# Moving one elementwise product of a state-space layer from GpSimd to VectorE

## The chip, the cores and the metric

The program runs on one core of one Trainium2 chip. The metric is the device time of the whole program in microseconds. Three runs of the kernel before took 3733.84, 3740.05 and 3741.89 us, so their median is 3740.05 us.

## The reference

The reference is a stack of four mixed layers on a tensor of 8 sequences of 512 tokens with 128 features (4096 tokens in all). The change touches the two selective state-space ("Mamba") parts, in layers 1 and 3. Cut to what matters, each computes

```
delta = softplus(dt @ dt_w + dt_b)              # 128 x 512 values per half and sequence
u     = delta * xc                              # xc: the convolved, SiLU'd input
h_t   = exp(delta_t * A) * h_{t-1} + u_t * B_t  # 16 states, scanned over the 512 tokens
y     = sum over states of h_t * C_t,  then (y + xc * D) * silu(z) @ w_out
```

Layer 1 does this forwards and backwards over each sequence with 256 inner features (two halves of 128 partitions), layer 3 forwards only with 128 inner features (one half). Beside it layer 1 runs its expert network, and layer 3 runs a small MLP with two layer norms. The product `u = delta * xc` is the step that the change moves.

## The kernel before

Everything of a layer lies in SBUF. The class `Mamba` works in units: one unit is one sequence in one direction. Layer 1 has 16 units of two halves (h0, h1), layer 3 has 8 units of one half. A unit has three parts.

- The front prepares a unit while the unit before is still being scanned. TensorE convolves the input (L1166), ScalarE applies SiLU (L1271), TensorE projects (L1184) and computes dt (L1194). ScalarE makes the parts of softplus in the buffer `mamba_work` (L1291, L1295, L1298, L1302), VectorE adds them to `mamba_delta` (L1364, "the softplus"), and GpSimd multiplies `mamba_delta` by `mamba_x` into `mamba_work` (L1420, "the product"). SyncE then copies delta and the product out into `mamba_delta_wide` and `mamba_u_wide` (L1449, four transfers for each half and tensor), after the last readers of the unit before are done with those.
- The scans: 8 turns of one item per half. For each item ScalarE makes the decays (L1316), VectorE makes the inputs in PSUM ("the fill", L1376, which reads PSUM and `mamba_u_wide`), VectorE scans 1024 columns (L1388), GpSimd multiplies the state by C (L1430), and TensorE sums over states (L1239). Layer 1 has 16 items a unit, layer 3 has 8.
- The back: VectorE adds the skip term (L1399) and gates (L1405), and TensorE projects back (L1252).

One pair of steps outside that chain is of use later. L1357 is the last step by which VectorE splits B and C into bfloat16 parts. It reads two SBUF tensors. L1940, L1942 and L1946 are comparisons and a product of the expert network's lists that also read only SBUF.

The order on each engine is written out beforehand. Every part of a unit is a generator that yields a planned time, in turns of 8.3 (layer 1, `PLAN1`) or 4.4 (layer 3, `PLAN3`), and `merged` interleaves the generators of an engine by those times. The times only sort instructions; on the chip each instruction starts when its engine comes to it and its semaphores are there. In the order of before, the product stands on GpSimd's queue at the softplus's planned time plus 0.8.

## Time and profile before

| | before |
|---|---|
| median of 3 runs | 3740.05 us |
| time of the profiled execution | 3740.05 us |
| its span | 3738.7 us |
| TensorE busy | 2974.0 us (80%) |
| VectorE busy | 2485.9 us (66%) |
| ScalarE busy | 2008.0 us (54%) |
| GpSimd busy | 1629.9 us (44%) |
| mean granted TensorE clock | 0.866 of full speed |

The profile describes one execution. In its rows PE is TensorE, DVE is VectorE, ACT is ScalarE, POOL is GpSimd and SP is SyncE. L1364 is a line of the kernel. Busy time is summed over instructions. The layer-1 stage with its scans runs from about 740 to 2036 us of the span, the layer-3 one from about 2300 to 2703 us.

### The profile page before, as it was taken

How to read it: one execution, taken by the hardware profiler on the slowest of the kernel's cores; microseconds unless marked ns; L12 is line 12 of the kernel's file. 1: busy time of each engine (PE TensorE's matmuls, PEld its weight loads, DVE VectorE, ACT ScalarE, POOL GpSimd, SP SyncE). 2: the span in 40 equal slices, each digit the busy share in tenths (PEclk: the TensorE clock that was granted, in tenths of full speed). 3: DMA queues.
4: the chain of work that ended last, by engine and by line, in shares of the span. 5: the costliest groups of instructions: out<-in, count | busy, mean ns of one | idle time of the engine just before them, and what ended most of it. 6: DMA issues, size and time to landing. Idle time of an engine off the chain costs nothing.

```text
span 3738.7 us, 42422 instructions
## 1 busy us (share of the span) xinstructions
PE 2974.0 (80%) x15618; PEld 1357.8 (36%) x15618; DVE 2485.9 (66%) x2851; ACT 2008.0 (54%) x3613; POOL 1629.9 (44%) x1005
## 2 busy tenths in 40 slices
PE   5799988955577788878785888888868888888876
PEld 2233333421222323222222643333335555555544
DVE  3887834369988887888786333777645665666553
ACT  1465651144467667767674221766535656556643
POOL 2211101124666776776766002555544444444341
PEclk7899998966778887788886998899889999999998
DMA  3222100111112111211122000100000000000000
GB/s 82 46 44 53 29 2 0 48 51 24 35 35 57 40 40 32 58 38 37 35 49 87 18 0 0 34 23 23 12 20 11 21 11 21 21 11 21 11 20 23
DMA packets 79738, 114.43 MB, mean 31 GB/s; under 512 B 16270, under 2 KB 49422, under 8 KB 78106
## 3 DMA queue, kind: packets, MB, share of 16 engines
q1 hardware_dynamic: 68268, 103.06, 11.4%
q0 software_dynamic: 11264, 8.66, 1.7%
q8 instruction: 124, 2.03, 0.2%
q14 instruction: 82, 0.67, 0.1%
HBM read 37.70 MB, written 17.33 MB: 15 GB/s over the span
## 4 chain that ended last, share of the span: by engine, by line
PE 47%; DVE 21%; ACT 14%; POOL 7%; issue 7%; DMA 2%; SPq 1%; POOLq 0%; DVEq 0%; ACTq 0%
DVE layer_mamba_state L1388 6%; PE psum L1166 4%; PE psum L1239 4%; ACT layer_mamba_decay L1316 3%; DVE psum L1376 3%; PE psum L2662 3%; PE psum L826 2%; PE psum L2219 2%; PE psum L958 2%; PE psum L2733 2%; DVE layer_peak L767 2%; POOL layer_qk L3054 2%; DVE layer_v_between L2946 2%; PE psum L2693 2%; ACT L1316 1%
## 5 line engine op out<-in xcount | busy, mean ns | idle before, releaser
L1430 POOL TENSOR_TENSOR layer_mamba_state<-layer_mamba_state,layer_mamba_c 128x1024 f32<-128x1024 f32 x320 | 784.0, 2467 | 352.7 <-DVE layer_mamba_state L1388 347.1
L1388 DVE TENSOR_TENSOR_SCAN layer_mamba_state<-layer_mamba_decay,psum 128x1024 f32<-128x1024 f32 x320 | 731.4, 2286 | 42.1 <-ACT layer_mamba_decay L1316 10.7
L1239 PE MATMUL psum<-layer_mamba_state,two_to_one 128*64 128x512 f32 x1280 | 425.6, 755 | 97.1 <-DVE layer_mamba_x L1405 80.6
L1316 ACT ACTIVATE layer_mamba_decay<-layer_mamba_delta_wide,layer_weights 128x511 f32<-128x511 f32 x640 | 416.1, 711 | 58.6 <-DMA layer_mamba_delta_wide<-layer_mamba_delta 29.0
L1376 DVE TENSOR_TENSOR psum<-psum,layer_mamba_u_wide 128x1024 f32<-128x1024 f32 x320 | 393.3, 1229 | 44.3 <-PE psum L1200 18.8
L767 DVE TENSOR_REDUCE layer_peak<-psum 128x2 f32<-128x1024 f32 x256 | 308.5, 1222 | 100.4 <-PE psum L738 96.0
L839 ACT ACTIVATE layer_exps<-psum 128x1024 f32<-128x1024 f32 x256 | 256.0, 1023 | 152.4 <-PE psum L806 152.4
L2853 ACT ACTIVATE layer_p<-psum,layer_stats 128x128 f32<-128x128 f32 x512 | 180.9, 369 | 137.5 <-DVE layer_stats L2975 137.2
L3059 POOL TENSOR_TENSOR layer_p<-layer_p,layer_stats 128x512 f32<-128x512 f32 x128 | 132.5, 1040 | 254.9 <-DVE layer_stats L2982 254.6
L3046 POOL TENSOR_TENSOR layer_qk<-layer_qk,layer_v_between 128x1024 f32<-128x1024 f32 x64 | 150.5, 2352 | 193.6 <-DVE layer_v_between L2946 191.7
L1326 ACT ACTIVATE layer_mamba_c<-psum 128x512 f32<-128x512 f32 x192 | 113.0, 588 | 190.0 <-PE psum L1200 189.6
L1200 PE MATMUL psum<-layer_mamba_bc,layer_mamba_pick 96*128 96x512 bf16 x384 | 155.2, 431 | 49.5 <-DVE psum L1376 34.2
L1239 PEld LDWEIGHTS psum<-layer_mamba_state,two_to_one 128*64 128x64 f32 x1280 | 76.0, 158 | 303.2 <-issue 243.2
L536 POOL TENSOR_TENSOR layer_gated<-layer_gated,attn 128x512 f32<-128x512 f32 x16 | 20.2, 1265 | 377.7 <-ACT layer_gated L531 377.7
L738 PE MATMUL psum<-layer_k_rows,layer_q_rows 48*128 48x512 bf16 x512 | 105.9, 415 | 71.6 <-DMA layer_k_rows<-qk_dram 32.6
L2975 DVE TENSOR_REDUCE layer_stats<-psum 128x4 f32<-128x512 f32 x128 | 87.6, 684 | 110.0 <-PE psum L2693 107.8
L2662 PE MATMUL psum<-layer_weights,layer_shifted 128*128 128x512 f32 x256 | 147.4, 705 | 16.4 <-DVE layer_shifted L2930 16.4
L2817 ACT ACTIVATE layer_v_between<-psum 128x512 f32<-128x512 f32 x128 | 75.3, 598 | 132.7 <-PE psum L2662 125.6
L3054 POOL TENSOR_TENSOR layer_qk<-layer_qk,layer_scale 128x1024 f32<-128x1024 f32 x64 | 120.3, 1901 | 47.6 <-DVE layer_scale L2962 47.6
L826 PE MATMUL psum<-layer_exps,layer_values 128*32 128x512 f32 x1024 | 139.0, 618 | 1.5 <-ACT layer_exps L839 0.9
L2693 PE MATMUL psum<-layer_qk 64*64 64x128 f32 (+1 forms) x2048 | 133.9, 270 | 0.0
L342 POOL CAST layer_peak_parts<-layer_less_peak 16x512 bf16<-16x512 f32 x8 | 4.8, 600 | 289.5 <-ACT layer_less_peak L756 289.5
(366 smaller groups left out, 6092.7 us busy)
## 6 DMA issues: line engine op xcount, KB each, us to landing
layer_mamba_delta_wide<-layer_mamba_delta SPq DMA_DIRECT2D x160, 128.0 KB, 2.3
layer_mamba_u_wide<-layer_mamba_work SPq DMA_DIRECT2D x160, 128.0 KB, 2.4
layer_v_between<-layer_v SPq DMA_DIRECT2D x16, 512.0 KB, 4.3
qk_dram<-layer_qk_parts SPq DMA_DIRECT2D x16, 384.0 KB, 3.0
layer_q_rows<-qk_dram SPq DMA_DIRECT2D x96, 64.0 KB
layer_k_rows<-qk_dram SPq DMA_DIRECT2D x96, 64.0 KB
layer_v_between<-layer_v SPq DMA_DIRECT2D x16, 384.0 KB, 5.6
layer_weights<-weights_dram SPq DMA_DIRECT2D x1, 4147.0 KB, 18.7
```

Source lines behind the costliest of these rows:

```text
L767: dve.tensor_reduce(self.peak[s][:, block, 2 * g:2 * g + 2], c.psum[:, at:at + 2, :], AX.X, ALU.max).then_inc(self.maxed, 1)
L826: m = pe.matmul(c.psum[32 * i:32 * i + 32, 6, :], values[:, block, head, :], self.exps[(2 * turn + half) % 4][:, j, :], start=block == 0, ...
L839: act.activation(self.exps[i % 4][:, :, :], c.psum[:, at:at + 2, :], ACT.Exp, scale=1.0 / float(np.sqrt(np.float32(DIM0)))).then_inc(self. ...
L1239: e = pe.matmul(c.psum[j * HALF:(j + 1) * HALF, self.sum_banks[h], :], c.two_to_one[:, :], self.state[i % len(self.state)][:, j, :], start ...
L1316: e = act.activation(decay[:, j, 1:SEQ], self.delta_wide[h][:, j, 1:SEQ], ACT.Exp, scale=rates[:, rate:rate + 1])
L1376: dve.tensor_tensor(self.fill, self.both(self.bank(("b", turn))), self.u_wide[h][:, :, :], ALU.mult).then_inc(self.filled, 1)
L1388: dve.tensor_tensor_scan(state, decay, self.fill.rearrange("p j t -> p (j t)"), 0.0, ALU.mult, ALU.add).then_inc(self.scanned, 1)
L1430: pool.tensor_tensor(state, state, self.both(self.c_wide[turn % self.C_BUFFERS][:, :]), ALU.mult).then_inc(self.multiplied, 1)
L2662: pe.matmul(c.psum[:, at, :], block, w[f"w{'qk'[which]}{d}"], start=True, stop=True).then_inc(self.heads_made[s], 1)
L2693: e = pe.matmul(c.psum[rows, at, i * P + gap:(i + 1) * P], q[rows, i, queries], k[rows, i, keys], start=False, stop=i == PAIRS3 - 1)
L2853: e = act.activation(p[:, i, :], scores[:, i, :], ACT.Exp, bias=stats[:, 0, i:i + 1], accum_out=stats[:, 1, i:i + 1])
L3054: pool.tensor_tensor(rows, rows, inverse, ALU.mult).then_inc(self.scaled[s], 1)
```

## The change

The product leaves GpSimd and is issued by VectorE, directly behind the softplus whose output it reads; it waits on the softplus's own semaphore. Nothing else is edited: the two semaphore lines only name `u_made` at another place. There are 16 x 2 + 8 x 1 = 40 such products. `pool_inputs` goes, so GpSimd has only its products with C (and what the layers merge in).

```
--- before.py
+++ after.py
@@ -1088,10 +1088,11 @@
         self.exp_made, self.log_made = sem("exp_made"), sem("log_made")
         self.decayed, self.c_copied, self.out_made = sem("decayed"), sem("c_copied"), sem("out_made")
 
-        self.split_made, self.bc_split, self.softplus = (sem(n) for n in ("split_made", "bc_split", "softplus"))
+        self.split_made, self.bc_split, self.softplus, self.u_made = (
+            sem(n) for n in ("split_made", "bc_split", "softplus", "u_made"))
         self.filled, self.scanned, self.y_made, self.y_gated = (sem(n) for n in ("filled", "scanned", "y_made", "y_gated"))
 
-        self.set_up, self.multiplied, self.u_made = sem("set_up"), sem("multiplied"), sem("u_made")
+        self.set_up, self.multiplied = sem("set_up"), sem("multiplied")
 
         self.delta_ready, self.u_ready = ([sem(f"{n}{h}") for h in H] for n in ("delta_ready", "u_ready"))
         self.pool_setup()
@@ -1362,6 +1363,8 @@
                 hold.wait_ge(self.relu_made, u * H + h + 1)
                 hold.wait_ge(self.log_made, u * H + h + 1)
                 dve.tensor_tensor(delta, self.bank(("dt", u, h)), self.work[h][:, :], ALU.add).then_inc(self.softplus, 1)
+                hold.wait_ge(self.softplus, u * H + h + 1)
+                dve.tensor_tensor(self.work[h][:, :], delta, self.x[slot][h][:, :], ALU.mult).then_inc(self.u_made, 1)
 
     def both(self, row):
         return row.rearrange("p (o t) -> p o t", o=1).broadcast_to([P, 2, SEQ])
@@ -1408,19 +1411,6 @@
 
 
     def pool(self):
-        return merged(self.pool_products(), self.pool_inputs())
-
-    def pool_inputs(self):
-        pool, hold, H = self.c.pool, self.c.pool_hold, self.halves
-        for u in range(self.units):
-            for h in range(H):
-                yield self.plan.front(u, self.plan.u[h]) + 0.8
-                hold.wait_ge(self.softplus, u * H + h + 1)
-                hold.wait_ge(self.x_made, u * H + h + 1)
-                pool.tensor_tensor(self.work[h][:, :], self.delta[h][:, :], self.x[u % 2][h][:, :], ALU.mult).then_inc(
-                    self.u_made, 1)
-
-    def pool_products(self):
         pool, hold = self.c.pool, self.c.pool_hold
         for turn, h, i, now in self.items(self.plan.multiply):
             yield now
```

The orders of TensorE, ScalarE and SyncE are the same before and after. In the changed kernel the line numbers are other: the softplus is L1365, the product L1367, the fill L1379, the scan L1391, and GpSimd's product with C is L1420.

VectorE in layer 1, ninth unit, before (softplus of h0 and h1 and the scans around them, which this list calls SCALAR_TENSOR_TENSOR; `mamba_work` and `mamba_delta` are the buffers above):

```order
L1388 SCALAR_TENSOR_TENSOR layer_mamba_state<-layer_mamba_decay,psum 128x1024
L1376 TENSOR_TENSOR psum<-psum,layer_mamba_u_wide 128x1024
L1364 TENSOR_TENSOR layer_mamba_delta<-psum,layer_mamba_work 128x512
L1388 SCALAR_TENSOR_TENSOR layer_mamba_state<-layer_mamba_decay,psum 128x1024
L1364 TENSOR_TENSOR layer_mamba_delta<-psum,layer_mamba_work 128x512
L1376 TENSOR_TENSOR psum<-psum,layer_mamba_u_wide 128x1024
L1388 SCALAR_TENSOR_TENSOR layer_mamba_state<-layer_mamba_decay,psum 128x1024
```

and the same place after:

```order
L1379 TENSOR_TENSOR psum<-psum,layer_mamba_u_wide 128x1024
L1365 TENSOR_TENSOR layer_mamba_delta<-psum,layer_mamba_work 128x512
L1367 TENSOR_TENSOR layer_mamba_work<-layer_mamba_delta,layer_mamba_x 128x512
L1391 SCALAR_TENSOR_TENSOR layer_mamba_state<-layer_mamba_decay,psum 128x1024
L1365 TENSOR_TENSOR layer_mamba_delta<-psum,layer_mamba_work 128x512
L1367 TENSOR_TENSOR layer_mamba_work<-layer_mamba_delta,layer_mamba_x 128x512
L1379 TENSOR_TENSOR psum<-psum,layer_mamba_u_wide 128x1024
L1391 SCALAR_TENSOR_TENSOR layer_mamba_state<-layer_mamba_decay,psum 128x1024
```

Each half's softplus now has its product right behind it, so h0's product stands ahead of a scan, and h1's product ahead of a fill.

GpSimd at the same place, before:

```order
L1430 TENSOR_TENSOR layer_mamba_state<-layer_mamba_state,layer_mamba_c 128x1024
L2003 DMA ffn_rows<-layer_given,layer_list 4096x128
L1430 TENSOR_TENSOR layer_mamba_state<-layer_mamba_state,layer_mamba_c 128x1024 x5
L1420 TENSOR_TENSOR layer_mamba_work<-layer_mamba_delta,layer_mamba_x 128x512 x2
L1430 TENSOR_TENSOR layer_mamba_state<-layer_mamba_state,layer_mamba_c 128x1024 x2
L1989 DMA layer_fetched_rows<-xn_rows,layer_list 128x136
```

and after:

```order
L1420 TENSOR_TENSOR layer_mamba_state<-layer_mamba_state,layer_mamba_c 128x1024
L1993 DMA ffn_rows<-layer_given,layer_list 4096x128
L1420 TENSOR_TENSOR layer_mamba_state<-layer_mamba_state,layer_mamba_c 128x1024 x7
L1979 DMA layer_fetched_rows<-xn_rows,layer_list 128x136
L1420 TENSOR_TENSOR layer_mamba_state<-layer_mamba_state,layer_mamba_c 128x1024 x2
```

The two products (L1420 before) are gone. The five products with C ahead of them and the two behind are now seven in a row, so the one that belongs to the scan between the two softpluses has nothing ahead of it but the scan itself.

## Rows read from the trace of the kernel before

**Rows 1.** The page, busy time by engine.

```profile
PE 2974.0 (80%) x15618; PEld 1357.8 (36%) x15618; DVE 2485.9 (66%) x2851; ACT 2008.0 (54%) x3613; POOL 1629.9 (44%) x1005
```

**Rows 2.** Groups by line: busy us, mean ns, idle before and releaser.

```profile
L1388 DVE TENSOR_TENSOR_SCAN layer_mamba_state<-layer_mamba_decay,psum 128x1024 f32<-128x1024 f32 x320 | 731.4, 2286 | 42.1 <-ACT layer_mamba_decay L1316 10.7 <-DVE psum L1376 0.5
L1364 DVE TENSOR_TENSOR layer_mamba_delta<-psum,layer_mamba_work 128x512 f32<-128x512 f32 x40 | 27.1, 681 | 33.7 <-ACT layer_mamba_work L1302 33.6
L1430 POOL TENSOR_TENSOR layer_mamba_state<-layer_mamba_state,layer_mamba_c 128x1024 f32<-128x1024 f32 x320 | 784.0, 2467 | 352.7 <-DVE layer_mamba_state L1388 347.1 <-ACT layer_mamba_c L1326 4.5
L1420 POOL TENSOR_TENSOR layer_mamba_work<-layer_mamba_delta,layer_mamba_x 128x512 f32<-128x512 f32 x40 | 51.5, 1292 | 84.8 <-DVE layer_mamba_delta L1364 84.7
```

**Rows 3.** Chain that ended last, one unit of layer 1: start, us, what.

```profile
1378.98 2.28 DVE layer_mamba_state L1388
...
1387.58 1.91 PE psum L1166 x4
...
1396.31 0.69 ACT layer_mamba_x L1271
...
1421.04 1.15 ACT layer_mamba_work L1302 x2
```

**Rows 4.** Timeline of VectorE, ninth unit: start, us, engine, line, idle before.

```profile
1415.05 2.29 DVE L1388 TENSOR_TENSOR_SCAN layer_mamba_state<-layer_mamba_decay,psum 128x1024 f32<-128x1024 f32 x1
...
1421.80 0.69 DVE L1364 TENSOR_TENSOR layer_mamba_delta<-psum,layer_mamba_work 128x512 f32<-128x512 f32 x1 [3.13 <-ACT layer_mamba_work L1302]
1422.41 2.28 DVE L1388 TENSOR_TENSOR_SCAN layer_mamba_state<-layer_mamba_decay,psum 128x1024 f32<-128x1024 f32 x1
1424.60 0.67 DVE L1364 TENSOR_TENSOR layer_mamba_delta<-psum,layer_mamba_work 128x512 f32<-128x512 f32 x1
1425.19 1.22 DVE L1376 TENSOR_TENSOR psum<-psum,layer_mamba_u_wide 128x1024 f32<-128x1024 f32 x1
```

**Rows 5.** Timeline of GpSimd in the same stretch.

```profile
1417.41 2.36 POOL L1430 TENSOR_TENSOR layer_mamba_state<-layer_mamba_state,layer_mamba_c 128x1024 f32<-128x1024 f32 x1 [1.27 <-DVE layer_mamba_state L1388]
1422.57 1.26 POOL L1420 TENSOR_TENSOR layer_mamba_work<-layer_mamba_delta,layer_mamba_x 128x512 f32<-128x512 f32 x1 [2.80 <-DVE layer_mamba_delta L1364]
1425.35 1.27 POOL L1420 TENSOR_TENSOR layer_mamba_work<-layer_mamba_delta,layer_mamba_x 128x512 f32<-128x512 f32 x1 [1.51 <-DVE layer_mamba_delta L1364]
```

**Rows 6.** Timelines of VectorE and GpSimd, around L1357.

```profile
1410.65 0.68 DVE L1357 TENSOR_TENSOR layer_mamba_bc<-layer_mamba_proj,layer_mamba_bc 32x512 bf16<-32x512 f32 x1
1338.97 1.30 DVE L1357 TENSOR_TENSOR layer_mamba_bc<-layer_mamba_proj,layer_mamba_bc 32x512 bf16<-32x512 f32 x1
1336.81 2.91 POOL L1430 TENSOR_TENSOR layer_mamba_state<-layer_mamba_state,layer_mamba_c 128x1024 f32<-128x1024 f32 x1
```

**Rows 7.** Timelines of VectorE and GpSimd, around L1942.

```profile
922.62 3.37 DVE L1942 TENSOR_TENSOR layer_in_place<-layer_spot,layer_weights 128x1024 bf16<-128x1024 f32 x1
921.73 3.18 POOL L1430 TENSOR_TENSOR layer_mamba_state<-layer_mamba_state,layer_mamba_c 128x1024 f32<-128x1024 f32 x1 [2.64 <-DVE layer_mamba_state L1388]
```

**Rows 8.** Timelines of GpSimd and VectorE, eighth unit.

```profile
1348.22 4.65 POOL L1430 TENSOR_TENSOR layer_mamba_state<-layer_mamba_state,layer_mamba_c 128x1024 f32<-128x1024 f32 x2
1350.13 0.69 DVE L1364 TENSOR_TENSOR layer_mamba_delta<-psum,layer_mamba_work 128x512 f32<-128x512 f32 x1 [2.51 <-ACT layer_mamba_work L1302]
```

**Rows 9.** Timelines of VectorE, GpSimd and TensorE, a unit of layer 3.

```profile
2415.26 0.68 DVE L1364 TENSOR_TENSOR layer_mamba_delta<-psum,layer_mamba_work 128x512 f32<-128x512 f32 x1
2414.91 2.36 POOL L1430 TENSOR_TENSOR layer_mamba_state<-layer_mamba_state,layer_mamba_c 128x1024 f32<-128x1024 f32 x1 [0.60 <-DVE layer_mamba_state L1388]
2421.63 1.98 PE L2494 MATMUL psum<-layer_mlp_normed,layer_weights 128*128 128x512 f32 x4 [1.35 <-ACT layer_mlp_normed L2405]
2426.70 1.98 PE L2494 MATMUL psum<-layer_mlp_normed,layer_weights 128*128 128x512 f32 x4 [0.64 <-ACT layer_hidden L2518]
```

**Rows 10.** Waits over the span: who for whom, us in total, times, longest.

```profile
SPq L1449 <- POOL layer_mamba_work L1420: 1.5, 2, 1.2
```

**Rows 11.** Chain that ended last, in the fourteenth unit of layer 1.

```profile
1801.15 2.23 POOL layer_mamba_work L1420 x2
```

## The prediction

> **What bounds the kernel now.** I read the busy times first. TensorE is at 80%, VectorE at 66%, GpSimd at 44% [rows 1], so no engine is the bound over the whole span. The chain of waits says where it passes in the two scan stages. In a typical unit of layer 1 it follows VectorE's scans, goes over to TensorE's convolution of the next unit, to ScalarE's SiLU and on to its last softplus part L1302 [rows 3]. After that it is VectorE's again. From one unit's softplus of h0 to the next one's are 1421.80 - 1350.13 = 71.7 us [rows 4, 8]. VectorE's idle before the softplus (3.13 us) ends with ScalarE's L1302 [rows 4]; behind the softplus it runs without a gap. So the unit is a ring: VectorE's dense stretch from the softplus to the gate starts the front of the next unit, and that front ends in the next softplus. The idle time ahead of the softplus is no reserve, because what ends it was itself started by VectorE. Both moved products land at the start of the dense stretch. GpSimd follows behind: its products with C waited 347.1 us for VectorE's scans [rows 2], and it begins one 0.07 us after a scan's end (1415.05 + 2.29 = 1417.34, then 1417.41) [rows 4, 5].
>
> **What the change takes away.** GpSimd loses 40 products of 1.29 us mean, 51.5 us [rows 2]. On the path this is worth next to nothing. The sends of u stand behind the four or eight sends of delta on SyncE, and in the whole span SyncE waited for the product only twice, 1.5 us in all [rows 10]. I take the gain only where GpSimd itself is on the chain, as in the fourteenth unit [rows 11]: 2.2 us there and some 1 us elsewhere, 3 us together, between 0 and 10.
>
> **What it adds, without contention.** The product has two SBUF inputs and 512 columns. The nearest row of that kind is L1357, 0.68 us for 512 columns [rows 6]. It waits for the softplus to finish (0.69 us, while the next instruction now starts 0.61 us after it, 1421.80 to 1422.41 [rows 4]), so the next instruction moves by about 0.08 + 0.68 = 0.75 us for each product. In layer 1 the first unit has slack, as its first scan waits for transfers. The 15 other units pay 2 x 0.75 = 1.5 us, 22.5 us together. In layer 3 seven units pay 0.75, of which TensorE's wait of 0.64 us [rows 9] absorbs most: 1 us. That makes about 24 us with nothing else in play.
>
> The Trainium skill ("GPSIMD Engine Reference", Key points) says that VectorE is about twice as fast for elementwise work, and the rows agree, 0.68 against 1.26 us. By that rule alone the move is a good trade. It prices the engines as though each ran alone and off the path, and would give no more than the 24 us above.
>
> **What it adds with contention.** L1357 reads two SBUF tensors, as the product will. With GpSimd idle it takes 0.68 us. At 1338.97 it took 1.30: a GpSimd product with C was running from 1336.81 to 1339.72, and L1357 ended at 1340.27, 0.55 us after that [rows 6]. L1942 shows the same on 1024 columns: it began at 922.62, GpSimd's product ended at 924.91, and L1942 ended at 925.99 after 3.37 us [rows 7]. So a VectorE instruction with two SBUF inputs stands still while a GpSimd product runs, and then does its own 0.55 us (512 columns). The softplus, fill and scan have one SBUF input or an input in PSUM; the scan takes 2.28 to 2.29 us always [rows 2, 4].
>
> The Trainium skill ("SBUF — State Buffer", Who interferes with whom) has this as a rule: a VectorE instruction with two SBUF inputs and a GpSimd one that reads SBUF exclude each other for a whole instruction, and the later one waits. The trace agrees (1.30 against 0.68). It speaks against the change, and the sum below is what it comes to here.
>
> Now the place in the order. *h0, ninth unit:* softplus 1421.80 to 1422.49, product ready at 1422.54. GpSimd had been idle since 1417.41 + 2.36 = 1419.77 [rows 5]. No conflict: +0.75 us. *h1:* the scan between the softpluses ends at T. GpSimd starts its product with C at T + 0.07, as nothing stands ahead of it any more, and runs 2.36 us, to T + 2.43. The softplus of h1 runs from T - 0.1 to T + 0.57, the product is ready at T + 0.62 and finds GpSimd running. It ends at T + 2.43 + 0.55 = T + 2.98, and the fill behind it starts at about T + 2.9 instead of T + 0.5 (1425.19 against 1424.69): +2.4 us. A typical unit of layer 1 so gets 0.75 + 2.4 = 3.2 us longer. In before GpSimd's products h0 and h1 delayed that product with C, so this clash is made by the change.
>
> Nine units have GpSimd idle at h0 in this way: 9 x 3.2 = 29 us. In six others GpSimd still works off products with C when h0's product is ready. In the eighth unit two of them run from 1348.22 to 1352.87 [rows 8]; softplus h0 ends at 1350.82, the product would end at 1352.87 + 0.55, so h0 costs 2.6 us and the unit 5.0. For the six I take 3.7 us each between 3.2 and 5.0: 22 us. Layer 1: 29 + 22 = 51, less the 3 us gained on GpSimd = 48 us.
>
> Layer 3 has one product a unit. At 2415.26 + 0.68 = 2415.94 the softplus is done, while GpSimd's product with C runs to 2414.91 + 2.36 = 2417.27 [rows 9]. The moved product ends at 2417.82, and the fill starts 1.9 us later than it did. This goes on to the norm step behind the next scan and to TensorE's L2494, whose wait at 2421.63 was for that norm. TensorE has 0.64 us of idle before the second L2494 [rows 9], so 1.25 us are left. Five units look so (6 us); in two later ones GpSimd starts 0.2 us behind the softplus and the cost is 2.4, of which I let 2 through (4 us). Layer 3: 10 us, between 1 and 16.
>
> The wait added (product on softplus) is on VectorE's own last instruction. Behind it stand the fills and scans, for which GpSimd and TensorE wait; they are the path already counted. SyncE's sends of u also wait for the fills of the unit before, which move along with VectorE, so the first fill of the next unit keeps its distance.
>
> **The sum.** 48 + 10 = 58 us. The profiled execution took 3740.05 us, with 3738.7 of span and 1.35 around it, and it is the median run itself. 3740 + 58 = 3798 us, +1.6%.
>
> **The rivals.**
> *No contention for this product* (it is f32 throughout, L1357 mixes types): 3740 + 24 = 3764 us. For it: only rows with a bfloat16 output show the stall. Against it: L1357 and L1942 differ in kind and behave alike. Chance 0.14.
> *More contention:* VectorE falls behind in the queue for SBUF, most products stand through a whole GpSimd product. Then h0 costs 3 us like h1: 15 x 5.4 = 81, and 16 in layer 3, 3740 + 97 = 3837 us. For it: the eighth unit. Against it: GpSimd is idle at h0 in nine units. Chance 0.10.
> *The idle takes it up:* the 3.13 us before each softplus [rows 4] were a reserve and the dense stretch may end later unpunished. Then nothing changes, 3740 us. Against it: rows 3 show the ring. Chance 0.05.
> *GpSimd is the true bound* (the other side): its products with C hold the sums, so each product taken away gives 1.29 us back while VectorE's delay hides under the sums. It decides if GpSimd is behind the scans at the unit's end. It would give 30 x 1.29 = 39 us, 3701 us. For it: rows 11. Against it: the 347 us that GpSimd waited for scans [rows 2]. Chance 0.03.
> The forecast has 0.68.
>
> **The numbers.** Predicted 3798 us. The range reaches down to the lock-free case, 3762, since it holds 0.14, and up to 3828, where half of the more-contention case is in. A difference under about 0.2% (7.5 us) can't be told from none. The two rivals that are not slower have 0.08; shares of the others that end there are small. Faster 0.03, same 0.04, slower 0.93.
>
> **What would show it.** Right: the product's row on VectorE, 40 times, with a minimum of 0.68 us and a mean near 1.75 (nine of 0.68, six of 2.2, fifteen of 2.35, seven of 1.9, three of 0.7); in layer 1 h1's row some 2.4 us long with GpSimd's product running through its start, h0's mostly 0.68; units of about 75 us where they were 71.7; VectorE's idle before the softplus still near 3 us. Wrong: all 40 rows at 0.7 us (no contention), unit length unchanged (reserve), or h1's product ahead of GpSimd's.

## The result, and the profile after

The changed kernel takes 3800.7 us in the median of four runs (3797.5 to 3813.8), the kernel before 3737.0 us in four runs beside it (3733.4 to 3741.9). The ratio is 1.0169, 95% interval [1.0154, 1.0184]: 63 us slower. The forecast was 3798 us, +58. The profiled execution spans 3802.1 us.

The page of the changed kernel, busy time by engine; it answers to [rows 1]:

```profile
PE 2981.2 (78%) x15540; PEld 1359.6 (36%) x15618; DVE 2549.9 (67%) x2891; ACT 2010.8 (53%) x3613; POOL 1582.8 (42%) x965
```

The groups by line of the changed kernel, which answer to [rows 2]: busy time, mean ns, idle before and what ended it. The first row is of the page, the others are of the stretch with layers 1 to 3 (740 to 2850 us).

```profile
L1420 POOL TENSOR_TENSOR layer_mamba_state<-layer_mamba_state,layer_mamba_c 128x1024 f32<-128x1024 f32 x320 | 780.8, 2450 | 521.0 <-DVE layer_mamba_state L1391 515.2
L1367 DVE TENSOR_TENSOR layer_mamba_work<-layer_mamba_delta,layer_mamba_x 128x512 f32<-128x512 f32 x40 | 69.0, 1724 | 1.4
L1365 DVE TENSOR_TENSOR layer_mamba_delta<-psum,layer_mamba_work 128x512 f32<-128x512 f32 x40 | 27.2, 680 | 35.8 <-ACT layer_mamba_work L1303 35.8
```

GpSimd has lost 47 us of work and waits 168 us more for VectorE's scans (515.2 against 347.1); before, it also waited 84.7 us for the softplus, and that wait is gone. VectorE has gained 64 us: 69.0 us of products, while its other instructions are 5 us shorter in sum. The idle ahead of the softplus is as long as before (35.8 us against 33.6), as it would be if it is no reserve.

The product's row has a mean of 1.72 us, where 0.69 is its own work. One line over the span, then VectorE and GpSimd in the ninth unit, to be held against [rows 4, 5]. (Columns: minimum, median and maximum in ns; then start, us, engine, line, idle before.)

```profile
L1367 DVE TENSOR_TENSOR layer_mamba_work<-layer_mamba_delta,layer_mamba_x x40: 691/1836/5191, 775.9 to 2709.5; 128x512 f32<-128x512 f32 x40
...
1440.44 0.69 DVE L1365 TENSOR_TENSOR layer_mamba_delta<-psum,layer_mamba_work 128x512 f32<-128x512 f32 x1 [3.55 <-ACT layer_mamba_work L1303]
1441.17 0.69 DVE L1367 TENSOR_TENSOR layer_mamba_work<-layer_mamba_delta,layer_mamba_x 128x512 f32<-128x512 f32 x1
1441.78 2.28 DVE L1391 TENSOR_TENSOR_SCAN layer_mamba_state<-layer_mamba_decay,psum 128x1024 f32<-128x1024 f32 x1
1443.97 0.66 DVE L1365 TENSOR_TENSOR layer_mamba_delta<-psum,layer_mamba_work 128x512 f32<-128x512 f32 x1
1444.67 2.42 DVE L1367 TENSOR_TENSOR layer_mamba_work<-layer_mamba_delta,layer_mamba_x 128x512 f32<-128x512 f32 x1
1447.02 1.22 DVE L1379 TENSOR_TENSOR psum<-psum,layer_mamba_u_wide 128x1024 f32<-128x1024 f32 x1
...
1435.63 2.37 POOL L1420 TENSOR_TENSOR layer_mamba_state<-layer_mamba_state,layer_mamba_c 128x1024 f32<-128x1024 f32 x1 [1.26 <-DVE layer_mamba_state L1391]
1444.20 2.35 POOL L1420 TENSOR_TENSOR layer_mamba_state<-layer_mamba_state,layer_mamba_c 128x1024 f32<-128x1024 f32 x1 [6.20 <-DVE layer_mamba_state L1391]
```

h0's product meets an idle GpSimd and takes 0.69 us. h1's is ready at 1444.67 and finds GpSimd's product with C, which began 0.14 us behind the scan (1441.78 + 2.28 = 1444.06) and ends at 1446.55. VectorE's product ends 0.54 us after that. The fill starts 3.05 us behind the start of h1's softplus, where it was 0.59 before.

The eighth unit, where GpSimd still works off two products with C at h0, answers to [rows 8]:

```profile
1363.42 2.38 DVE L1367 TENSOR_TENSOR layer_mamba_work<-layer_mamba_delta,layer_mamba_x 128x512 f32<-128x512 f32 x1
1365.73 2.27 DVE L1391 TENSOR_TENSOR_SCAN layer_mamba_state<-layer_mamba_decay,psum 128x1024 f32<-128x1024 f32 x1
...
1360.60 4.65 POOL L1420 TENSOR_TENSOR layer_mamba_state<-layer_mamba_state,layer_mamba_c 128x1024 f32<-128x1024 f32 x2
```

GpSimd's pair ends at 1365.25 and the product 0.55 us later.

Whole units, from one softplus of h0 to the next, give the sum. Columns: us, busy time and instructions of each engine, granted clock, DMA share, GB/s. Before: the eighth and ninth unit, and the fifth one of layer 3.

```profile
1350.13:1421.80 71.67, 55.92 (x168) 18.78 (x168) 61.57 (x41) 53.89 (x77) 52.20 (x27) 0.83 0.20 44
1421.80:1498.80 77.00, 61.94 (x204) 25.84 (x204) 62.16 (x43) 53.88 (x77) 58.53 (x33) 0.81 0.20 40
2511.24:2559.18 47.94, 42.20 (x143) 18.07 (x143) 34.85 (x28) 32.33 (x51) 25.84 (x15) 0.93 0.10 23
```

After, the same units:

```profile
1362.69:1440.44 77.75, 58.89 (x168) 19.62 (x168) 66.38 (x43) 54.00 (x77) 49.87 (x25) 0.79 0.18 40
1440.44:1517.50 77.06, 60.88 (x204) 25.23 (x204) 65.28 (x44) 53.88 (x77) 56.03 (x31) 0.83 0.20 40
2558.95:2610.17 51.22, 44.26 (x145) 18.44 (x143) 36.59 (x29) 32.66 (x52) 24.63 (x14) 0.87 0.09 21
```

VectorE's work grew by 4.8, 3.1 and 1.7 us in these three units, the units by 6.1, 0.1 and 3.3. So a unit doesn't grow by what VectorE gained. What moves with it is TensorE, at the same number of matmuls in layer 1: it is busy 3.0 us longer in the eighth unit, 1.1 us shorter in the ninth and 2.1 us longer in layer 3, and the granted clock moves the other way each time (0.83 to 0.79, 0.81 to 0.83, 0.93 to 0.87).

Fifteen of layer 1's sixteen units, from the first softplus of h0 to the sixteenth, before and after:

```profile
776.50:1939.92 1163.42, 854.57 (x2742) 308.81 (x2742) 999.63 (x797) 764.26 (x1096) 774.47 (x397) 0.79 0.18 40
775.15:1979.15 1204.00, 865.67 (x2742) 310.88 (x2742) 1047.05 (x826) 764.81 (x1096) 739.04 (x367) 0.78 0.18 39
```

The thirty products in that stretch take 51.3 us, VectorE's work grows by 47.4 and the time by 40.6. Over the seven units of layer 3 (first softplus to eighth) it grows by another 20.2, from 310.2 to 330.4 us, and some 4 us more come behind the last softplus. The forecast had 48 and 10.

Where the 3.3 us of layer 3 come from is seen on TensorE. Start, us, engine, line, idle before. Before:

```profile
2516.90 1.98 PE L2494 MATMUL psum<-layer_mlp_normed,layer_weights 128*128 128x512 f32 x4 [1.76 <-ACT layer_mlp_normed L2405]
2518.72 0.38 PE L1200 MATMUL psum<-layer_mamba_bc,layer_mamba_pick 96*128 96x512 bf16 x1
2519.03 1.08 PE L1239 MATMUL psum<-layer_mamba_state,two_to_one 128*64 128x512 f32 x4
...
2522.17 1.98 PE L2494 MATMUL psum<-layer_mlp_normed,layer_weights 128*128 128x512 f32 x4 [0.85 <-ACT layer_hidden L2518]
```

After, the same matmuls; ahead of them the product on VectorE, and behind them the granted clock (last but two) of 4 us each:

```profile
2559.67 1.84 DVE L1367 TENSOR_TENSOR layer_mamba_work<-layer_mamba_delta,layer_mamba_x 128x512 f32<-128x512 f32 x1
...
2566.48 3.78 PE L2484 MATMUL psum<-layer_mlp_normed,layer_weights 128*128 128x512 f32 x4 [4.12 <-ACT layer_mlp_normed L2395]
2570.06 0.63 PE L1201 MATMUL psum<-layer_mamba_bc,layer_mamba_pick 96*128 96x512 bf16 x1
2570.62 1.59 PE L1240 MATMUL psum<-layer_mamba_state,two_to_one 128*64 128x512 f32 x4
...
2573.26 1.88 PE L2484 MATMUL psum<-layer_mlp_normed,layer_weights 128*128 128x512 f32 x4
...
2558.95:2562.95 4.00, 3.31 (x21) 1.86 (x19) 3.86 (x5) 3.97 (x6) 2.00 (x1) 1.00 0.00 0
2562.95:2566.95 4.00, 0.47 (x1) 0.47 (x2) 3.87 (x4) 1.10 (x4) 0.29 (x1) 0.74 0.56 131
2566.95:2570.95 4.00, 4.00 (x7) 1.14 (x8) 2.29 (x1) 2.55 (x4) 4.00 (x3) 0.50 0.56 131
```

The delayed norm step leaves TensorE idle for 4.12 us instead of 1.76. After that idle time the four matmuls run at a granted clock of 0.50, the level of 1.2 GHz, and take 3.78 us instead of 1.98. The Trainium skill ("TensorE: Matmul & The Clock Gate", What's actually happening) says that TensorE loses its full clock when it idles and gets it back after a spell of dense work. The trace agrees: 1.98 us behind the idle time of 1.76 us, 3.78 us behind the one of 4.12.

Against the unit's softplus, the first L2494 (now L2484) starts 1.87 us later than before (7.53 instead of 5.66 us behind it). The slower matmuls behind it then add 1.80 us, 0.25 us (L1201) and 0.51 us (L1240). The 0.85 us of idle ahead of the second L2494 are used up, and that one starts 3.4 us later.

### The profile page after: what moved, and what is told of

Same layout as the page of the kernel before. It is cut to its first block, busy times and chain, and to the rows that moved or that the text cites. A ratio compares the mean times of both kernels' runs of the same rounds, so it can differ in the third digit from the quotient of the medians.

```text
span 3802.1 us, 42304 instructions
## 1 busy us (share of the span) xinstructions
PE 2981.2 (78%) x15540; PEld 1359.6 (36%) x15618; DVE 2549.9 (67%) x2891; ACT 2010.8 (53%) x3613; POOL 1582.8 (42%) x965
## 4 chain that ended last, share of the span: by engine, by line
PE 45%; DVE 27%; ACT 12%; issue 7%; POOL 5%; DMA 1%; SPq 0%; POOLq 0%; DVEq 0%; ACTq 0%
DVE layer_mamba_state L1391 9%; DVE psum L1379 4%; PE psum L1167 4%; PE psum L1240 3%; PE psum L2652 3%; PE psum L826 2%; ACT layer_mamba_decay L1317 2%; PE psum L2209 2%; PE psum L958 2%; PE psum L2723 2%; PE psum L2683 2%; POOL layer_qk L3044 2%; DVE layer_peak L767 2%; DVE layer_v_between L2936 1%; PE psum L1253 1%
## 5 line engine op out<-in xcount | busy, mean ns | idle before, releaser
L1420 POOL TENSOR_TENSOR layer_mamba_state<-layer_mamba_state,layer_mamba_c 128x1024 f32<-128x1024 f32 x320 | 780.8, 2450 | 521.0 <-DVE layer_mamba_state L1391 515.2
L1391 DVE TENSOR_TENSOR_SCAN layer_mamba_state<-layer_mamba_decay,psum 128x1024 f32<-128x1024 f32 x320 | 731.3, 2285 | 41.7 <-ACT layer_mamba_decay L1317 10.3
L1240 PE MATMUL psum<-layer_mamba_state,two_to_one 128*64 128x512 f32 x1280 | 439.2, 778 | 97.4 <-DVE layer_mamba_x L1408 86.8
L1379 DVE TENSOR_TENSOR psum<-psum,layer_mamba_u_wide 128x1024 f32<-128x1024 f32 x320 | 393.1, 1228 | 40.9 <-PE psum L1201 18.8
L1201 PE MATMUL psum<-layer_mamba_bc,layer_mamba_pick 96*128 96x512 bf16 x384 | 158.5, 437 | 80.8 <-DVE psum L1379 67.0
L1240 PEld LDWEIGHTS psum<-layer_mamba_state,two_to_one 128*64 128x64 f32 x1280 | 77.6, 161 | 310.1 <-issue 258.1
L1201 PEld LDWEIGHTS psum<-layer_mamba_bc,layer_mamba_pick 96*128 96x128 bf16 x384 | 36.1, 104 | 289.3 <-issue 160.1
```

The costliest lines, as they stand in the source:

```text
L1201: return self.c.pe.matmul(self.c.psum[:, at, :], self.pick[:, row // 2, :], self.bc[slot][:, :], start=True, stop=True)
L1240: e = pe.matmul(c.psum[j * HALF:(j + 1) * HALF, self.sum_banks[h], :], c.two_to_one[:, :], self.state[i % len(self.state)][:, j, :], start ...
L1379: dve.tensor_tensor(self.fill, self.both(self.bank(("b", turn))), self.u_wide[h][:, :, :], ALU.mult).then_inc(self.filled, 1)
L1391: dve.tensor_tensor_scan(state, decay, self.fill.rearrange("p j t -> p (j t)"), 0.0, ALU.mult, ALU.add).then_inc(self.scanned, 1)
L1420: pool.tensor_tensor(state, state, self.both(self.c_wide[turn % self.C_BUFFERS][:, :]), ALU.mult).then_inc(self.multiplied, 1)
```

## The experiments

Two theories. One: the loss is VectorE's time, most of it the time that its product, with two SBUF inputs, stands still behind a GpSimd instruction (the contention). The other: it is TensorE's clock, or GpSimd's order, and the contention is a bystander. Each expectation below states its own theory A and rival B, and the letters change their meaning from one run to the next. All ratios are to the kernel before, run on the same chip beside them.

### The product without its second SBUF input

```diff
-                dve.tensor_tensor(self.work[h][:, :], delta, self.x[slot][h][:, :], ALU.mult)
+                dve.tensor_tensor(self.work[h][:, :], self.bank(("dt", u, h)), self.x[slot][h][:, :], ALU.mult)
```

(The bank is also held until the product is done. u lacks the logarithm's part here.)

> The changed kernel, with the product at the same place in VectorE's order and of the same size, but its first input is the softplus's PSUM bank and not the delta tile in SBUF, so it has one SBUF input. (u then lacks the logarithm part of the softplus.) Theory A, the product's price is mostly standing still behind GpSimd's products with C: every one of the 40 rows is near 0.7 us, the h1 clash is gone, and the kernel is 20 to 28 us slower than before instead of 64. Rival B, the price is the place on VectorE's critical stretch, whatever the operands: the rows still average 1.7 us or the units still grow by 3 us, and the kernel stays 55 to 65 us slower than before. The side question: TensorE's granted clock in layer 3's units, 0.93 before and 0.87 after. If it fell because TensorE waited longer for the late norm step, it is back at 0.92 or more here.

Measured: 3761.5 against 3732.4 us, ratio 1.0079 [1.0056, 1.0103], +29 us. The product's row over the span:

```profile
L1367 DVE TENSOR_TENSOR layer_mamba_work<-psum,layer_mamba_x x40: 691/691/692, 777.2 to 2671.2; 128x512 f32<-128x512 f32 x40
```

All forty rows are at 0.69 us, in the same place of the order and beside the same GpSimd products. So the wait belongs to the second SBUF input, and with it go 0.0090 of the ratio, 34 of 63 us (23 to 44 by the intervals). GpSimd's order is that of the changed kernel here, so it can account for no more than a part of the 29 us that are left; 40 products of 0.69 us are 27.6 us by themselves. The 24 us worked out for no contention stand against these 29, just above the 20 to 28 expected.

The side question came out half. In layer 3's third and sixth unit the clock is at 0.92 and 0.93, about as before, but in the fourth and fifth it is at 0.89 and 0.87. There TensorE waited 2.5 and 3.0 us for the norm step, and the four matmuls behind took 2.9 and 3.4 us. A delay of 0.7 us on VectorE can already cost clock.

### The product behind the next scan

```diff
...
+            for h in range(H):
+                yield plan.front(u, plan.u[h]) + late[h]
+                hold.wait_ge(self.softplus, u * H + h + 1)
+                dve.tensor_tensor(self.work[h][:, :], self.delta[h][:, :], self.x[u % 2][h][:, :], ALU.mult).then_inc(self.u_made, 1)
```

(In place of the product in the front; late is 0.1 and 2.3 us for h0 and h1 in layer 1, 2.42 in layer 3.)

> The changed kernel with each product moved on VectorE from directly behind its softplus to directly behind the next scan, all values computed. There the product is at VectorE's head about 0.1 us before GpSimd can begin its product with C for that scan. Theory A (whoever comes first has the second input to itself): the rows are 0.6 to 0.7 us, GpSimd's product with C behind them shows some 0.5 us more, and the kernel is 20 to 28 us slower than before, like the version with the PSUM input. Rival B (GpSimd always wins, or the stall has to do with the instruction and not with what runs on GpSimd): rows near 2.4 us in all 40 places and a time 65 us or more above before.

Measured: 3756.2 us, ratio 1.0069 [1.0052, 1.0086], +26 us. The product's row over the span, and one place on VectorE and GpSimd:

```profile
L1374 DVE TENSOR_TENSOR layer_mamba_work<-layer_mamba_delta,layer_mamba_x x40: 665/668/3957, 776.3 to 2671.9; 128x512 f32<-128x512 f32 x40
...
1430.81 2.28 DVE L1398 TENSOR_TENSOR_SCAN layer_mamba_state<-layer_mamba_decay,psum 128x1024 f32<-128x1024 f32 x1
1433.01 0.67 DVE L1374 TENSOR_TENSOR layer_mamba_work<-layer_mamba_delta,layer_mamba_x 128x512 f32<-128x512 f32 x1
...
1433.23 2.66 POOL L1427 TENSOR_TENSOR layer_mamba_state<-layer_mamba_state,layer_mamba_c 128x1024 f32<-128x1024 f32 x1 [5.47 <-DVE layer_mamba_state L1398]
```

Both inputs are in SBUF again, but now VectorE is first: its product starts at 1433.01, GpSimd's at 1433.23, and GpSimd's shows 2.66 us instead of 2.36 (+0.3, where 0.5 was expected). The one that comes second pays. The same operation at the same count costs 26 us here and 63 in the changed kernel; what the move changes is its place and, with it, who is first. In three of the forty rows GpSimd was already at work, and they take 0.93, 3.20 and 3.96 us.

### The product taken away altogether

```diff
-        return merged(self.pool_products(), self.pool_inputs())
+        return self.pool_products()
```

(The kernel before, with u not computed; SyncE's sends of it wait for the softplus instead.)

> The kernel before with the product taken off GpSimd and put nowhere (the transfers of u carry what the logarithm step left, so u is not computed). It measures what GpSimd's relief is worth by itself. My theory: between 0 and 5 us faster than before, since SyncE waited for the product 1.5 us in all. Rival (GpSimd is the bound of the scan stages): 30 x 1.29 = 39 us faster.

Measured: 3726.3 us, ratio 0.9989 [0.9979, 0.9998], -4 us. GpSimd's products with C over the span:

```profile
L1430 POOL TENSOR_TENSOR layer_mamba_state<-layer_mamba_state,layer_mamba_c 128x1024 f32<-128x1024 f32 x320 | 781.1, 2451 | 467.9 <-DVE layer_mamba_state L1388 460.9 <-ACT layer_mamba_c L1326 5.8
```

The 51.5 us of products taken off GpSimd, and most of the 84.7 us that it waited for the softplus ahead of them, turn up in its wait for VectorE's scans (347.1 to 460.9, +113.8). This is the rival "GpSimd is the true bound" by itself: it would have given 39 us and gives 4 (1 to 8 by the interval). In the trace the stretch from the first to the sixteenth softplus of h0 is as long as before, 1163.1 against 1163.4 us.

### Extra matmuls in TensorE's wait of layer 3

```diff
-                hold.wait_ge(self.second.done, b + 1)
...
+                for _ in range(3 if f == 0 else 0):
+                    pe.matmul(c.psum[:, at, :], c.ident[:, :], w["w1"][:, :], start=True, stop=True)
+                hold.wait_ge(self.second.done, b + 1)
```

(The changed kernel, with three more matmuls a unit whose results are overwritten.)

> The changed kernel with three matmuls of 512 columns more on TensorE ahead of the first MLP matmul in each of layer 3's eight units, where TensorE waits 4.1 us in the changed kernel; they write a bank that the real matmul overwrites. Theory A, layer 3 lost 20 us and not the 13 us that its products took because TensorE's clock falls to 1.2 GHz in that wait and the matmuls behind it take 3.8 us instead of 2.0: the granted clock of a unit of layer 3 returns from 0.87 to 0.92 or more, and the kernel is 7 to 13 us faster than the changed one. Rival B, the clock is a bystander and the order of the norm and MLP steps costs the rest: the same time as the changed kernel or up to 6 us slower.

Measured: 3780.8 us, ratio 1.0133 [1.0104, 1.0163]. Against the changed kernel's 1.0169 that is 13 us less by the ratios. The two intervals overlap, but the traces say the same: the seven units of layer 3 take 317.8 us instead of 330.4, and layer 1 is as in the changed kernel (1204.2 against 1204.0 us). TensorE, in the unit shown above:

```profile
2553.43 2.84 PE L2484 MATMUL psum<-layer_weights,ident 128*128 128x512 f32 x6
2557.21 1.98 PE L2486 MATMUL psum<-layer_mlp_normed,layer_weights 128*128 128x512 f32 x4 [0.94 <-ACT layer_mlp_normed L2395]
2559.34 1.08 PE L1240 MATMUL psum<-layer_mamba_state,two_to_one 128*64 128x512 f32 x4
```

The wait is filled, and the matmuls behind are back at 1.98 and 1.08 us. VectorE's rows haven't changed: its product still takes 1.83 to 1.84 us, but from one softplus to the next there are 48.7 us (2549.68 to 2598.38) instead of 51.2. The granted clock of such a unit is back at 0.92. Of the 3.3 us that it grew, 0.8 is left, which is nearer to the 1.25 that the prediction had after TensorE's idle time. All seven units together are 7.6 us longer than before, where the prediction had 10 for layer 3. So with the clock held up, the prediction's account of layer 3 comes out.

### Layer 1 alone, layer 3 alone

```diff
-                hold.wait_ge(self.softplus, u * H + h + 1)
-                dve.tensor_tensor(self.work[h][:, :], delta, self.x[slot][h][:, :], ALU.mult).then_inc(self.u_made, 1)
+                if H == 2:
+                    hold.wait_ge(self.softplus, u * H + h + 1)
+                    dve.tensor_tensor(self.work[h][:, :], delta, self.x[slot][h][:, :], ALU.mult).then_inc(self.u_of[h], 1)
```

(Layer 1 alone; for layer 3 alone the condition is H == 1. The other products stay on GpSimd, as before, with a semaphore for each half.)

> The product is on VectorE in layer 1 alone (32 products) and stays on GpSimd in layer 3 (8). From the two traces the shift between before and after is 40 us at the end of layer 1 and 20 us more in layer 3. If the two layers' costs are independent: 38 to 43 us slower than before. By the prediction's sum it would be 48. Rival (the delay of layer 1 is what makes layer 3 lose): the whole 60 us.

> The product is on VectorE in layer 3 alone. Independent costs: 18 to 24 us slower than before, granted clock of a unit of layer 3 0.87. By the prediction's sum it would be 10. Rival (layer 3 loses only behind a late layer 1): 0 to 5 us.

Measured: layer 1 alone 3776.5 against 3730.8 us, ratio 1.0121 [1.0102, 1.0140], +45 us (38 to 52); layer 3 alone 3756.8 us, 1.0075 [1.0052, 1.0098], +28 us (19 to 37). The first interval holds the prediction's 48, the 38 to 43 expected and the 40 of the traces. The second is almost three times the prediction's 10 and lies above the 18 to 24 expected, though its interval reaches down to them; in its trace the seven units of layer 3 grow by 19.6 us, as in the changed kernel. The fifth unit of layer 3, in the kernel with the change in layer 3 alone:

```profile
2510.56:2561.83 51.27, 44.37 (x144) 18.45 (x144) 36.60 (x29) 32.70 (x52) 24.61 (x14) 0.87 0.09 21
```

It is the unit of the changed kernel again (51.22 us, clock 0.87), so the loss in layer 3 is made there and not carried over from layer 1. The two parts add to 73 against 63 for the whole; with intervals of 7 and 9 us to either side that is no contradiction.

### The first half alone

```diff
+                if H == 2 and h == 0:
+                    hold.wait_ge(self.softplus, u * H + h + 1)
+                    dve.tensor_tensor(self.work[h][:, :], delta, self.x[slot][h][:, :], ALU.mult).then_inc(self.u_of[h], 1)
```

> In layer 1 h0's product is on VectorE and h1's is back on GpSimd at its old place; layer 3 as before. Theory A (h1's product costs because it meets GpSimd's product with C, h0's mostly does not): 15 x 0.75 and some stalls in the units where GpSimd is behind, 11 to 18 us slower than before, so a third of layer 1's cost with half of its products. Rival B (each product costs alike): half of layer 1's 40 us, 20 us.

Measured: 3751.0 us, ratio 1.0061 [1.0039, 1.0083], +23 us with 15 to 31 in the interval. Sixteen products on VectorE, in one row by line:

```profile
L1369 DVE TENSOR_TENSOR layer_mamba_work<-layer_mamba_delta,layer_mamba_x 128x512 f32<-128x512 f32 x16 | 18.3, 1146 | 0.5
```

The sixteen products take 18.3 us. The time lies nearer to the 20 us of "each product costs alike" than to the 11 to 18 of the theory, but its interval holds both and decides nothing. The trace decides more, because it leaves out the time ahead of layer 1, which none of these edits touches and which still varies by 11 us between the traces (first softplus at 769.7 to 780.9 us). From the first to the sixteenth softplus of h0 this kernel takes 1173.5 us, 10 more than before, where both products together cost 40.6. So h0 is a quarter of layer 1's cost in the traces and h1 the rest, some 30 us where 15 x 2.4 = 36 were forecast. Traces of one and the same layer-1 code differ by 3 us in this stretch (1160.0 and 1163.4).

### Extra matmuls in the kernel before

If longer waits of TensorE make the change dearer, the waits that are there already should cost something as well.

```diff
+        for u in range(self.units if self.halves == 2 else 0):
+            now = plan.after(u, 0) + 15.9
+            yield now
...
+            for _ in range(3):
+                pe.matmul(c.psum[:, at, :], c.ident[:, :], self.conv[self.name(u)][:, 0:SEQ], start=True, stop=True)
```

> The kernel before with three matmuls of 512 columns more on TensorE in each of layer 1's 16 units, in the 3.8 us in which TensorE waits for VectorE's gate, ahead of the matmuls L1239 and L1252 (2.0 and 2.6 us at a granted clock of half, 1.1 and about 1.6 at full). Theory A (TensorE's clock falls in that wait and the path pays for it): 10 to 35 us faster than before. Rival B (the clock there does not bound the ring, or the extra matmuls come too late to hold it): within 5 us of before or slower by the time that they hold TensorE up.

Measured: 3711.7 against 3730.8 us, ratio 0.9948 [0.9929, 0.9967]: 19 us faster than the kernel before. TensorE at the gate, in the twelfth unit of the kernel before:

```profile
1678.11 1.98 PE L1239 MATMUL psum<-layer_mamba_state,two_to_one 128*64 128x512 f32 x4 [3.78 <-DVE layer_mamba_x L1405]
1680.02 3.09 PE L1252 MATMUL psum<-layer_mamba_x,layer_fwd_out 128*128 128x512 f32 x4
```

And in the same unit with the extra matmuls:

```profile
1658.81 2.84 PE L1209 MATMUL psum<-layer_fwd_conv,ident 128*128 128x512 f32 x6 [0.69 <-ACT layer_mamba_c L1339]
1661.90 1.08 PE L1252 MATMUL psum<-layer_mamba_state,two_to_one 128*64 128x512 f32 x4 [0.25 <-DVE layer_mamba_x L1418]
1662.91 1.98 PE L1265 MATMUL psum<-layer_mamba_x,layer_fwd_out 128*128 128x512 f32 x4
```

They fill the wait of 3.78 us. The same four matmuls (L1239, here L1252) take 1.08 us instead of 1.98, and the four of the projection back (L1252, here L1265) 1.98 us instead of 3.09, where the expectation had about 1.6. The stretch from the first to the sixteenth softplus of h0 is 18 us shorter than before, so the whole gain is made in layer 1.

### Extra matmuls everywhere, before and after

The kernel before and the changed kernel, each with the three matmuls above, three more ahead of the dt matmuls of a unit of layer 1, and in layer 3 one (before) or three (after).

```diff
+            for _ in range(3 if H == 2 and h == 0 else 0):
+                pe.matmul(c.psum[:, at, :], c.ident[:, :], self.conv[name][:, 0:SEQ], start=True, stop=True)
+            hold.wait_ge(self.proj_kept, u + 1)
```

> The kernel before with extra matmuls at three waits of TensorE: the three a unit of layer 1 ahead of the gate as in the run that was 19 us faster, three more a unit of layer 1 ahead of the dt matmul L1194 (TensorE waits 3.85 us there, and L1194 and the L1239s around it run at half clock, about 2.0 us a pair instead of 1.1), and one a unit in layer 3 ahead of the first MLP matmul. Theory A (the clock's fall in waits is on the ring's path): up to 2.3 us a unit more in layer 1, 30 to 50 us faster than before in all. Rival B (the dt matmuls are not what the unit waits for): 15 to 22 us faster, as with the first filler alone.

> The changed kernel with the same extra matmuls (three a unit in layer 3, where its wait is longer). Its distance to the kernel before with the extra matmuls is the price of the change with TensorE's clock held up in both. Theory A, the price is the time VectorE loses to the product (its 37 rows on the path sum to 67 us in the changed kernel's trace, of which the prediction let 58 through) and the clock only spreads it unevenly over the units: 50 to 65 us between the two. Rival B, a good part of the 64 us is TensorE's clock: 40 us or less between the two.

Measured: 3708.5 against 3735.5 us, ratio 0.9935 [0.9921, 0.9950], -24 us; and 3762.4 us, 1.0068 [1.0056, 1.0080], +25 us. The first is the fastest kernel of this study. Its 24 us lie between the 15 to 22 and the 30 to 50 of its expectation, so neither side is borne out. In the trace, the group ahead of the dt matmuls does bring something: the stretch from the first to the sixteenth softplus of h0 is 9 us shorter than with the first group alone (1135.9 against 1145.3). The matmuls added in layer 3 take 3 us of it back there. But the second group doesn't hold the clock everywhere. One place of it:

```profile
1673.12 2.74 PE L1194 MATMUL psum<-layer_fwd_conv,ident 128*128 128x512 f32 x6
1677.13 1.12 PE L1196 MATMUL psum<-layer_mamba_proj,layer_weights 8*128 8x512 f32 x2 [1.27 <-ACT layer_mamba_proj L1298]
...
1679.52 2.07 PE L1196 MATMUL psum<-layer_mamba_proj,layer_weights 8*128 8x512 f32 x2
1681.52 1.98 PE L1254 MATMUL psum<-layer_mamba_state,two_to_one 128*64 128x512 f32 x4
```

In spite of them the dt matmuls and the sums that follow run at the lower level here (L1254 x4 in 1.98 us, against 1.08 at full clock). Why the clock fell in this place although the wait was filled but for 1.27 us stays open.

What counts for the question is the distance between the two: 0.0133 of 3735, 50 us (43 to 57 by the intervals). With these waits of TensorE filled in both kernels the change still costs 50 of its 63 us, so VectorE's time is most of the loss and TensorE's clock some 13 us of it, give or take 9. The traces put those 13 us into layer 3, whose seven units grow by 6.9 us between the two kernels with fillers and by 20.2 between the two without. In layer 1 they show nothing of the kind: its stretch grows by 52.9 us with fillers and by 40.6 without. (The trace of the changed kernel with fillers is of its slowest run, 3773.9 us where the median is 3762.4, so the 52.9 may be some us too high.)

## Why the prediction was nearly right, and where it wasn't

- **The path.** Right on the whole. The idle ahead of the softplus stayed (33.6 to 35.8 us over the span), and the rival of a reserve is out. But not every microsecond got through: in layer 1 the products took 51.3 us and the units grew by 40.6.
- **GpSimd's relief, 3 us.** In keeping with the 4 us (1 to 8) measured with the product gone, though no trace shows them in layer 1.
- **Without contention, 24 us.** Right in size, somewhat low: 29 us with one input in PSUM, 26 us with the product behind the scan.
- **Contention.** Right in mechanism, and in size on average. In the fifteen later units of layer 1 h0 took 0.69 us in nine, and h1 took 2.42 or 2.43 us in ten; its other five rows are anything from 0.69 to 5.19. The eighth unit's h0 took 2.38 (its cost was forecast as 2.6); the mean is 1.72 (1.75 forecast). The six units with a busy GpSimd were given 22 us, their twelve rows sum to 26.7; the other nine were given 29, and their rows sum to 26.3. Taking the second SBUF input away gave 34 us back, which leaves no room for the rival "no contention"; the whole loss is 34 us short of "more contention". Still, that rival's wait through a second GpSimd product exists: it is the row of 5.19 us, shown at the end.
- **Layer 1, 48 us.** 45 us timed, 40.6 in the traces. The evenness was wrong, though: units were to grow by 3.2 or up to 5.0, and in the traces they grew by anything from -0.8 to 6.1. The fifth and eighth, where the granted clock fell from 0.83 to 0.79, grew by 6.0 and 6.1 us, the ninth and tenth, where it rose by 0.02 and 0.04, by 0.1 and 0.3. That the clock is the cause here is not shown. Some luck is in the average: the rows sum to about 53 us in the fifteen units, 2 more than the 51 forecast, and the path let fewer of them through.
- **Layer 3, 10 us.** This is the step that failed: "TensorE has 0.64 us of idle before the second L2494 [rows 9], so 1.25 us are left". It took the matmuls between the delayed norm step and that idle time at a fixed duration, so TensorE's clock is a term put at nothing without a reason. The product's row was right (1.83 or 1.84 us in five units, 2.33 and 2.34 in the two later ones), and the idle time ahead of the second L2494 did swallow its part. But the delay lengthened TensorE's wait ahead of the first L2494 from 1.76 to 4.12 us, and the matmuls behind cost 2.6 us more at the lower clock (1.8 us of them the four of L2484). A unit grew by 3.3 us; the term measures 20 us in the trace and 28 (19 to 37) timed alone. With the wait filled, 0.8 us a unit is left, 7.6 us in all.
- **The sum.** 58 against 63. Layer 1's term is four fifths of the sum and was near; by the traces it was 7 us too high, and layer 3's, with the 4 us behind its last softplus, 14 too low. Part of the closeness is that these two errors cancel. The prediction had no term for TensorE's clock; with fillers in both kernels that term is 63 - 50 = 13 us, give or take 9.

## What to carry over

Before moving an instruction with two SBUF inputs to VectorE, look which GpSimd instruction will be running when its inputs are ready, and price it at the rest of that instruction plus its own time, or at two of them where the next one follows without a gap; if it must go there, give it a PSUM input or put it so that it starts ahead of GpSimd's. Where TensorE waits for the delayed chain, also price the matmuls behind the longer wait at the lower clock before you let idle time swallow the delay. Waits of 3 to 4 us that come back in every unit can be worth filling with matmuls that nobody reads: three a unit in one such place gave 19 us here.

## What the runs showed of the chip that I had not expected

- A longer wait of TensorE can be dearer than its length. In layer 3, 1.84 us more on VectorE became 3.3 us a unit, since four matmuls went from 1.98 to 3.78 us and the sums behind from 1.08 to 1.59.
- More work made the kernel faster: three extra matmuls in each unit of layer 1 gave a ratio of 0.9948, with more of them in two other places 0.9935.
- The exclusion is by whole instructions. GpSimd first: VectorE's 0.69 us become 2.42. VectorE first: GpSimd's 2.36 become 2.66. The Trainium skill ("SBUF — State Buffer", Who interferes with whom) says that the later of the two waits for the other's whole instruction, and both rows agree. The second case costs 0.3 us on an engine that waits 515.2 us for scans anyway, the first 1.7 us on the path.
- Two GpSimd products that follow each other without a gap can hold VectorE up as one. In the fourteenth unit h1's product starts together with the first of them and ends 0.55 us behind the second, though it was there 2.3 us before the second began. So it isn't simply the order of arrival that counts. Why VectorE doesn't get in between stays open.

```profile
1828.10 5.19 DVE L1367 TENSOR_TENSOR layer_mamba_work<-layer_mamba_delta,layer_mamba_x 128x512 f32<-128x512 f32 x1
1828.10 4.64 POOL L1420 TENSOR_TENSOR layer_mamba_state<-layer_mamba_state,layer_mamba_c 128x1024 f32<-128x1024 f32 x2
```
